# Routing in six pieces between gatings on VectorE, query fill on ScalarE, joint stack loads, and two combine products a burst step

## The chip, the cores and the metric

One Trainium2 chip (trn2), 8 cores, each with its own 1,024 of the 8,192 token rows; nothing passes between cores. The metric is the device time of the slowest core in microseconds.

## The reference

For 32 sequences of 256 tokens of width 128:

```
xn  = layernorm(x)
q, k, v = xn @ Wq.T, xn @ Wk.T, xn @ Wv.T          # 16 heads of 8
# causal window of 64 keys, the first 63 given (last_k_init, last_v_init)
attn = softmax(q . k_window / sqrt(8)) . v_window;  attn = attn @ Wo.T
scores = sigmoid(xn @ gate_w.T)                     # 32 experts in 8 groups of 4
sc = scores + gate_bias;  group score = sum of the 2 best of a group
4 best groups kept, the 8 best experts in them chosen by sc
w = scores of the chosen / their sum * 2.5
routed = sum_e w_e * (silu(xn @ w_gate_e.T) * (xn @ w_up_e.T)) @ w_down_e.T   # 64 hidden units each
shared = silu(xn @ sh_gate.T) * (xn @ sh_up.T) @ sh_down.T
out = x + attn + routed + shared
```

## The kernel before, in words

A core has two blocks of 512 tokens (two sequences each). The experts are taken as 17 pairs (16 of two routed experts, the last the shared one); pair and block make a unit, 34 units, n = 2 x pair + block. A unit is: `gate` (L695) and `up` (L714) on TensorE, each three products of 512 columns (`product`, L586: weights and data are split into a high and a low fp32r part) into one of three PSUM banks in turn; `silu` (L958) on ScalarE; the gating product of the two on VectorE (`hidden_up`, L1187); for a routed pair `combine_broadcast` (L681), which spreads the combine weights into the bank pC, and the product with it on VectorE (`hidden_weighted`, L1199); `high` (L966) on ScalarE and `low` (L513) on GpSimd, the two parts of the hidden values; and `down` (L726), three products that add into the block's output bank. gate(n) waits for the gating of unit n - 2, up(n) for SiLU n - 1, a broadcast for the weighting before it, since pC is one bank.

The first six units (`EARLY`) go otherwise: ScalarE copies the up bank (`up_copy`, L953) and GpSimd multiplies (`early_hidden`, L507), while VectorE does the routing in one run (L1265 to L1269, functions from L1108). It ends in MRP; `combine_rows` (L670) transposes that at unit 8.

Attention: queries and keys are split in three bf16 parts (`front_part1`, `front_rest`, `front_part2`, `front_part3` on ScalarE, VectorE and GpSimd), stored to DRAM so that every head has 48 rows of (part pairing, dimension), and loaded back as stacks QS and KS (48 of 128 partitions; `load_stacks`, L417). Other rows of the stacks hold a one-hot pattern (`fill_queries`, L1045) and the window's mask (`fill_keys`, L1052), written by VectorE before the loads. Per block there are 16 `max_scores` (L642), two a unit from unit `MAX_FROM`, whose maxima VectorE takes (`maxima`, L1169); they are split, transposed (`max_rows`) and put into QS by DMA. One unit later, at `ATT_AT`, comes the burst: eight steps u of `scores` for the next step (L735), exponentials on ScalarE (L980) and `weigh` (L751), with down products, the broadcasts of eight units and their VectorE products between. Three `normalise` pieces (L1209) on VectorE follow, and `project_out` (L773).

The order is written out by hand: per unit, tables say what lies beside it (`V_AT`, `ROWS_AT`, `MAX_FROM`, `weighted_at`, `down_at`; L76 to L132), and each engine's program runs the units in the order of n. Every engine takes its own instructions in order; SP issues all loads and stores but the expert weights from chunk 2 on, which ScalarE issues (L851). The queue of SP, in order: inputs, key rows of the window's start, parts of block 0, stacks of block 0, residual, parts of block 1, maxima rows, stacks of block 1. `max_scores` waits for the loads of its own sequence (`NSTK`) and for the key rows (s_kis).

## Time and profile before

| what | us |
|---|---|
| median of 3 runs (163.94 to 165.86) | 165.07 |
| profiled execution, time | 166.07 |
| its span on the slowest core, core 1 | 164.3 |
| spans of cores 0 to 7 | 159.1, 164.3, 162.8, 159.2, 161.1, 159.7, 161.5, 159.1 |
| busy on core 1: TensorE / VectorE / ScalarE / GpSimd | 138.7 / 122.1 / 95.8 / 87.0 |

The rows below are of core 1 where no other core is named. Times are microseconds from the start of the core's span, unless marked ns. PE is TensorE, DVE VectorE, ACT ScalarE, POOL GpSimd, SPq the queue of SP that issues DMAs. Matmul ends are modelled, so back-to-back ones overlap in the rows.

### The profile page before, as it was taken

How to read it: one execution, taken by the hardware profiler on the slowest of the kernel's cores; microseconds unless marked ns; L12 is line 12 of the kernel's file. 1: busy time of each engine (PE TensorE's matmuls, PEld its weight loads, DVE VectorE, ACT ScalarE, POOL GpSimd, SP SyncE). 2: the span in 40 equal slices, each digit the busy share in tenths (PEclk: the TensorE clock that was granted, in tenths of full speed). 3: DMA queues.
4: the chain of work that ended last, by engine and by line, in shares of the span. 5: the costliest groups of instructions: out<-in, count | busy, mean ns of one | idle time of the engine just before them, and what ended most of it. 6: DMA issues, size and time to landing. Idle time of an engine off the chain costs nothing.

```text
span 164.3 us, 3824 instructions; the slowest of 8 cores (159.1 to 164.3 us)
## 1 busy us (share of the span) xinstructions
PE 138.7 (84%) x1490; PEld 101.9 (62%) x1490; DVE 122.1 (74%) x260; ACT 95.8 (58%) x175; POOL 87.0 (53%) x84
## 2 busy tenths in 40 slices
PE   6585999970399999989399869999999999699981
PEld 6474868740277666756277656667677767477750
DVE  5899999999929977885433986985788344447993
ACT  8973498980075553545868735423352766887830
POOL 8696769980056449339456534163091355366630
PEclk9955799997559999999999987999999999999999
DMA  4910329589999932003002989930010000000003
GB/s 133 240 35 0 96 48 341 88 168 125 126 125 196 393 104 80 4 0 108 0 6 69 128 80 143 129 97 0 0 54 0 0 12 0 4 4 4 2 4 128
DMA packets 17264, 13.44 MB, mean 82 GB/s; under 512 B 6495, under 2 KB 14814, under 8 KB 17246
## 3 DMA queue, kind: packets, MB, share of 16 engines
q1 hardware_dynamic: 16238, 10.64, 36.7%
q10 hardware_dynamic: 1008, 2.56, 5.8%
q8 instruction: 12, 0.20, 0.5%
q14 instruction: 6, 0.05, 0.2%
HBM read 9.27 MB, written 3.77 MB: 79 GB/s over the span
## 4 chain that ended last, share of the span: by engine, by line
PE 50%; DVE 36%; issue 5%; DMA 5%; SPq 1%; POOL 1%; ACT 0%; DVEq 0%
PE pR L588 7%; PE pR L589 6%; PE pR L590 6%; PE pC L692 5%; PE pF L655 5%; PE pO L588 4%; DVE KS L1058 4%; PE pR L769 4%; DVE RD L1229 3%; PE pF L746 3%; PE pO L589 3%; PE pO L590 3%; DVE HID L1207 3%; DMA QS<-MT 2%; DMA X<-x 2%
## 5 line engine op out<-in xcount | busy, mean ns | idle before, releaser
L516 POOL TENSOR_TENSOR HL<-HID,HH 128x512 fp32r<-128x512 f32 x34 | 43.8, 1287 | 49.3 <-ACT HH L972 49.3
L964 ACT ACTIVATE SG<-pR 128x512 f32<-128x512 f32 x28 | 16.7, 598 | 40.0 <-PE pR L590 39.9
L588 PE MATMUL pR<-xh,gu_hi 128*128 128x512 f32 x68 | 32.7, 481 | 8.0 <-DVE HID L1197 7.6
L1197 DVE TENSOR_TENSOR HID<-pR,SG 128x512 f32<-128x512 f32 x28 | 19.2, 690 | 20.0 <-issue 13.1
L1207 DVE TENSOR_TENSOR HID<-HID,pC 128x512 f32<-128x512 f32 x32 | 21.8, 681 | 10.9 <-PE pC L692 10.9
L589 PE MATMUL pR<-xl,gu_hi 128*128 128x512 f32 x68 | 27.7, 407 | 0.0
L590 PE MATMUL pR<-xh,gu_lo 128*128 128x512 f32 x68 | 27.4, 403 | 0.0
L972 ACT ACTIVATE HH<-HID 128x512 fp32r<-128x512 f32 x34 | 21.5, 633 | 9.8 <-DVE HID L1207 4.3
L1173 DVE TENSOR_REDUCE NM<-pF 128x4 f32<-128x512 f32 x32 | 20.5, 684 | 2.6 <-PE pF L655 2.5
L588 PEld LDWEIGHTS pR<-xh,gu_hi 128*128 128x128 f32 x68 | 13.6, 200 | 11.0 <-issue 8.0
L980 ACT ACTIVATE PT<-pF 128x512 f32<-128x512 f32 x32 | 17.3, 594 | 3.0 <-PE pF L746 3.0
L588 PE MATMUL pO<-HH,d_hi 128*128 128x512 f32 x34 | 17.1, 504 | 0.0
L692 PE MATMUL pC<-CTP,SEL 96*128 96x512 bf16 x32 | 12.4, 389 | 5.4 <-DVE HID L1207 5.3
L590 PEld LDWEIGHTS pR<-xh,gu_lo 128*128 128x128 f32 x68 | 13.2, 194 | 3.3
L493 POOL TENSOR_TENSOR gu_lo<-w_raw,gu_hi 128x512 fp32r<-128x512 f32 (+1 forms) x9 | 11.3, 1251 | 6.8 <-ACT gu_hi L865 6.8
L589 PEld LDWEIGHTS pR<-xl,gu_hi 128*128 128x128 f32 x68 | 13.4, 198 | 2.3
L589 PE MATMUL pO<-HL,d_hi 128*128 128x512 f32 x34 | 13.7, 402 | 0.0
L590 PE MATMUL pO<-HH,d_lo 128*128 128x512 f32 x34 | 13.6, 401 | 0.0
L746 PEld LDWEIGHTS pF<-QS,KS 128*128 128x128 bf16 x256 | 9.0, 100 | 5.3 <-issue 5.0
L746 PE MATMUL pF<-QS,KS 128*128 128x64 bf16 x256 | 10.6, 196 | 1.3 <-DMA QS<-MT 1.3
L655 PEld LDWEIGHTS pF<-KS,QS 128*64 128x64 bf16 x256 | 7.8, 112 | 6.1 <-issue 6.1
L769 PE MATMUL pR<-PT,V 128*32 128x64 f32 x512 | 10.9, 228 | 0.0
(140 smaller groups left out, 236.4 us busy)
## 6 DMA issues: line engine op xcount, KB each, us to landing
w_raw<-w_experts ACTq DMA_DIRECT2D x6, 384.0 KB, 4.8
QS<-q_dram SPq DMA_DIRECT2D x4, 384.0 KB, 12.2
KS<-k_dram SPq DMA_DIRECT2D x4, 384.0 KB, 13.9
KS<-k_dram SPq DMA_DIRECT2D x4, 288.0 KB, 12.3
w_raw<-w_experts SPq DMA_DIRECT2D x2, 384.0 KB, 6.6
q_dram<-QP SPq DMA_DIRECT2D x2, 384.0 KB, 5.1
k_dram<-KP SPq DMA_DIRECT2D x2, 384.0 KB, 6.0
X<-x SPq DMA_DIRECT2D x2, 256.0 KB, 3.8
```

The source lines that it names most:

```text
L516: pool.tensor_tensor(HL[:, n % HH_SLOTS, :], HID[:, n % HID_SLOTS, :], HH[:, n % HH_SLOTS, :].bitcast(f32), ALU.subtract).then_inc(s_hl, 1)
L588: nc.tensor.matmul(dst, hi, m_hi, start=start, stop=False)
L589: nc.tensor.matmul(dst, hi, m_lo, start=False, stop=False)
L590: return nc.tensor.matmul(dst, lo, m_hi, start=False, stop=stop)
L692: nc.tensor.matmul(pC[:, :], SEL[:, j * P:(j + 1) * P], CTP[:, b * TB:(b + 1) * TB], start=True, stop=True).then_inc(s_cb, 1)
L746: last = nc.tensor.matmul(dst[:, i * WIN:(i + 1) * WIN], KS[:, w % 2, h, s, (w // 2) * P:(w // 2 + 1) * P], QS[:, h, q0:q0 + WIN], start=T ...
L769: last = nc.tensor.matmul(dst[32 * g:32 * g + 32, cols], V[:, u, v0:v0 + HG * DH], p, start=i % 2 == 0, stop=i % 2 == 1)
L972: nc.scalar.activation(HH[:, n % HH_SLOTS, :], HID[:, n % HID_SLOTS, :], copy).then_inc(s_hh, 1)
L980: nc.scalar.activation(PT[:, k % 4, :], front("s", b, k)[:, :], ACT.Exp).then_inc(used("s", b, k)[0], 1)
L1173: v.tensor_reduce(NM[:, t, hg * HG:(hg + 1) * HG], front("max", b, k)[:, :].rearrange("p (h r) -> p h r", h=HG), AX.X, ALU.max, negate=Tru ...
L1197: v.tensor_tensor(HID[:, n % HID_SLOTS, :], up_bank(n)[:, :], silu_at(n), ALU.mult).then_inc(s_h1, 1)
L1207: v.tensor_tensor(h, h, pC[:, :], ALU.mult).then_inc(s_hid, 1)
```

## The change

- The gating product of every unit is on VectorE; `up_copy` and `early_hidden` go. The routing is cut into six functions, and one follows the gating of each of the units 0 to 5. `route_scores` stays ahead of the units.
- `fill_queries` moves to ScalarE, at its start, in two halves; the selection matrix moves behind SiLU 1 and is written by one copy over 96 partitions after three small ones. VectorE does two key fills ahead of `front_low`. GpSimd zeroes half of V ahead of rstd and half after part 3.
- SP stores each part as it is done. A part of the keys goes to all its rows (4 DMAs in all), a part of the queries likewise. The stacks of block 0 are loaded for both sequences at once, behind one semaphore; rows of queries and of the odd keys are then 1 KB pieces, not 512 bytes. The window's key rows are loaded after them, then block 1's parts are stored, ahead of the residual's load.
- The first burst is at unit 18, the maxima start at 8 and 19, the values at 3 and 27. In a burst, two broadcasts lie in a step until none is left; the first weighting is ahead of the unit's gating, and all three normalisations are behind the weightings. `BURST_LAG` 3 lets a down product come a step earlier.
- With the tables so worked out: units 9 to 17 weight one unit each, the burst eight (units 9 to 16) with eight down products (before: 10 to 17 with seven); the second burst weights the same units and has seven down products and a tail of three (before six and four).

The diff, cut to its core:

```diff
-    PAIRS = [(0, 3), (3, 5), (5, 6)]
+    NPART = 3
+    Q_ROWS = ((slice(0, 3),), (slice(3, 5),), (slice(5, 6),))
+    K_ROWS = ((slice(0, 4, 3), slice(5, 6)), (slice(1, 5, 3),), (slice(2, 3),))
...
-    EARLY = 6
...
-    ATT_AT = {19: 0, 33: 1}
+    ATT_AT = {18: 0, 33: 1}
...
-    BURST_LAG = 4
+    BURST_LAG = 3
...
-    V_AT = {6: (0, 0), 7: (0, 1), 28: (1, 0), 29: (1, 1)}
-    ROWS_AT = {8: [("c", 0)], 17: [("m", 0)], 29: [("m", 1)]}
-    MAX_FROM = {9: 0, 20: 1}
+    V_AT = {3: (0, 0), 4: (0, 1), 27: (1, 0), 28: (1, 1)}
+    ROWS_AT = {8: [("c", 0)], 16: [("m", 0)], 28: [("m", 1)]}
+    MAX_FROM = {8: 0, 19: 1}
...
-        NSTK = (3, 4)
+        NSTK = (2 + SEQ, 3 + 1)
...
@@ sync
+            def store_rows(dst, parts, a, rows, sem):
+                for r in rows:
+                    n = len(range(r.start, r.stop, r.step or 1))
+                    sp.dma_start(dst[:, r, :],
+                                 parts[:, a:a + 1, :].broadcast_to([P, n, parts.shape[2]])).then_inc(sem, 16)
+            def store_parts(b):
+                for a in range(NPART):
+                    sp.wait_ge((s_p1, s_p2, s_p3)[a], 2 * b + 1)
+                    store_rows(q_dram[b], QP, a, Q_ROWS[a], s_pst[b])
+                    sp.wait_ge((s_p1, s_p2, s_p3)[a], 2 * b + 2)
+                    store_rows(k_dram[b], KP, a, K_ROWS[a], s_pst[b])
...
+            def load_stacks(b, s0, s1):
+                own = slice(s0 * L, s1 * L)
+                sem = s_stk[b][s0]
+                keys = stacked(k_dram[b])
+                sp.dma_start(QS[0:M_ROW, :, own], stacked(q_dram[b])[:, :, own]).then_inc(sem, 16)
+                for s in range(s0, s1):
                     sp.dma_start(KS[0:M_ROW, 0, :, s, WIN:L],
+                                 keys[:, :, s * L:(s + 1) * L - WIN]).then_inc(sem, 16)
+                sp.dma_start(KS[0:M_ROW, 1, :, s0:s1, :].rearrange("p h s r -> p h (s r)"),
+                             keys[:, :, own]).then_inc(sem, 16)
...
-            store_repeated(ki_dram, kip, s_kid)
-            store_query_parts(0)
-            store_key_parts(0)
+            for a in range(NPART):
+                store_rows(ki_dram, kip, a, K_ROWS[a], s_kid)
+            store_parts(0)
+            sp.wait_ge(s_pst[0], 16 * NPST)
+            sp.wait_ge(s_qfill, 2)
             sp.wait_ge(s_kmask, KEY_FILLS)
+            load_stacks(0, 0, SEQ)
             load_key_init()
-            sp.wait_ge(s_qfill, 2)
-            load_stacks(0)
+            store_parts(1)
             sp.wait_ge(*filled("x", NBLK - 1))
             for b in range(NBLK):
                 sp.dma_start(XR[:, b, :], x_t[b]).then_inc(s_xr, 16)
-            store_query_parts(1)
-            store_key_parts(1)
             max_rows(0)
-            load_stacks(1)
+            sp.wait_ge(s_pst[1], 16 * NPST)
+            for s in range(SEQ):
+                sp.wait_ge(*ready("s", 0, 2 * NQ * (s + 1) - 1))
+                own = slice(s * L, (s + 1) * L)
+                sp.dma_start(QS[M_ROW:M_ROW + 3, :, own], QS[M_ROW + 3:M_ROW + 6, :, own]).then_inc(s_stk[1][s], 16)
+                load_stacks(1, s, s + 1)
...
@@ gpsimd
             pool.wait_ge(s_mask, 5)
+            pool.memset(V[:, 0:NU // 2, :], 0.0).then_inc(s_vz, 1)
...
-            pool.memset(V[:, 0:6, :], 0.0).then_inc(s_vz, 1)
             weights_low(0)
             weights_low(1)
-            pool.memset(V[:, 6:, :], 0.0).then_inc(s_vz, 1)
             front_part3(0, 0)
             front_part3(0, 1)
-            for n in range(EARLY):
-                early_hidden(n)
+            pool.memset(V[:, NU // 2:NU, :], 0.0).then_inc(s_vz, 1)
...
@@ tensor, max_scores and the burst
-                if k % (NT * NG // SEQ) == 0:
+                if k == 0 or b > 0 and k % (NT * NG // SEQ) == 0:
...
                     for u in range(NU):
-                        for w in casts[u + 1:u + 2]:
-                            combine_broadcast(w)
                         if down_at[n][u:u + 1] not in ([], [None]):
                             down(down_at[n][u])
+                        for w in casts[2 * u + 1:2 * u + 2]:
+                            combine_broadcast(w)
                         if u + 1 < NU:
                             scores(b, 2 * u + 2)
                             scores(b, 2 * u + 3)
+                        for w in casts[2 * u + 2:2 * u + 3]:
+                            combine_broadcast(w)
                         weigh(b, u)
...
@@ scalar
+            def fill_queries(h0, h1):
+                act.wait_ge(s_ident, 2)
+                nc.scalar.activation(QS[:, h0:h1, :].rearrange("p h (c q) -> p (h c) q", q=WIN),
+                                     ident[:, MASK_ROW:P].rearrange("p (a q) -> p a q", a=1)
+                                     .broadcast_to([P, (h1 - h0) * NT * 2, WIN]), copy).then_inc(s_qfill, 1)
...
-            selection()
+            fill_queries(0, H // 2)
+            fill_queries(H // 2, H)
...
                 silu(n)
-                if n < EARLY:
-                    up_copy(n)
+                if n == 1:
+                    selection()
...
@@ vector
-            fill_queries(0, 13)
             front_variance(0)
             front_variance(1)
             front_norm(0)
             front_shift(1)
-            fill_queries(13, H)
             fill_keys(0)
+            fill_keys(1)
             front_low(0)
             front_low(1)
-            fill_keys(1)
...
             route_scores()
-            route_groups()
-            route_group_mask()
-            route_experts()
-            route_weights()
+            routing = (route_groups, route_top_groups, route_group_mask, route_experts, route_weights, route_parts)
             for n in range(UNITS):
...
-                if n >= EARLY:
-                    hidden_up(n)
-                for i, w in enumerate(weighted_at[n]):
+                first_weighted = 1 if n in ATT_AT else 0
+                for w in weighted_at[n][:first_weighted]:
                     hidden_weighted(w)
-                    if n in ATT_AT and i == BURST_WEIGHTED - 3:
-                        normalise(ATT_AT[n], 0)
+                hidden_up(n)
+                for w in weighted_at[n][first_weighted:]:
+                    hidden_weighted(w)
+                if n < len(routing):
+                    routing[n]()
...
-                    for piece in range(1, NP):
+                    for piece in range(NP):
                         normalise(ATT_AT[n], piece)
```

## Rows read from the trace of the kernel before

**Rows 1.** Timeline of TensorE (start, length, line, shapes, idle before); core 1, then core 0.

```profile
43.67 0.77 PE L588 MATMUL pR<-xh,gu_hi 128*128 128x512 f32 x1 [7.64 <-DVE HID L1197]
...
48.74 0.84 PE L655 MATMUL pF<-KS,QS 128*64 128x128 bf16 x16
...
42.80 0.64 PE L655 MATMUL pF<-KS,QS 128*64 128x128 bf16 x16 [1.83 <-DMA KS<-k_dram]
```

**Rows 2.** Timeline of VectorE during the routing, then of GpSimd beside it.

```profile
26.01 1.27 DVE L1118 TENSOR_TENSOR pmax<-SB_ 128x128 f32<-128x128 f32 x1
...
33.58 0.23 DVE L1124 TENSOR_TENSOR GS<-g 128x64 f32<-128x64 f32 x1
...
42.84 1.28 DVE L1197 TENSOR_TENSOR HID<-pR,SG 128x512 f32<-128x512 f32 x2
...
25.64 7.82 POOL L511 TENSOR_TENSOR HID<-HID 128x512 f32<-128x512 f32 x6
```

**Rows 3.** Timeline of the front: VectorE, ScalarE, GpSimd.

```profile
9.13 3.23 DVE L1048 COPY QS<-identb 128x1536 bf16<-128x1536 bf16 x1
...
14.49 1.27 DVE L1094 TENSOR_TENSOR xl<-pF,xh 128x512 fp32r<-128x512 f32 x2
...
15.69 1.21 DVE L1058 COPY KS<-maskb 128x4096 bf16<-128x4096 bf16 x1
...
2.15 5.75 ACT L949 ACTIVATE SEL<-ident 32x2048 bf16<-32x2048 f32 x3
...
23.55 0.60 ACT L964 ACTIVATE HID<-pR 128x512 f32<-128x512 f32 x1
...
9.14 2.81 POOL L544 MEMSET V<- 128x3264 f32 x1
...
23.54 2.15 POOL L505 TENSOR_TENSOR KP<-QKF,KP 128x512 bf16<-128x512 f32 x1
```

**Rows 4.** Timeline of SP's queue, core 1, then core 0.

```profile
25.71 1.60 SPq L406 DMA_DIRECT2D k_dram<-KP  x3
...
31.17 0.30 SPq L425 DMA_DIRECT2D QS<-q_dram  x1
...
28.92 0.30 SPq L425 DMA_DIRECT2D QS<-q_dram  x1
```

**Rows 5.** DMA packets in windows of 1 us, from 30, 38 and 41 us.

```profile
DMA packets 936, 0.13 MB, mean 132 GB/s; under 512 B 920, under 2 KB 936, under 8 KB 936
...
DMA packets 282, 0.11 MB, mean 113 GB/s; under 512 B 224, under 2 KB 282, under 8 KB 282
...
DMA packets 226, 0.11 MB, mean 114 GB/s; under 512 B 4, under 2 KB 226, under 8 KB 226
```

**Rows 6.** Timeline of TensorE in the first burst, then one row of VectorE.

```profile
79.11 0.63 PE L746 MATMUL pF<-QS,KS 128*128 128x64 bf16 x16 [1.26 <-DMA QS<-MT]
...
82.17 0.38 PE L692 MATMUL pC<-CTP,SEL 96*128 96x512 bf16 x1 [1.53 <-DVE HID L1207]
...
86.32 0.39 PE L692 MATMUL pC<-CTP,SEL 96*128 96x512 bf16 x1
...
88.40 0.39 PE L692 MATMUL pC<-CTP,SEL 96*128 96x512 bf16 x1
...
89.78 0.39 PE L692 MATMUL pC<-CTP,SEL 96*128 96x512 bf16 x1
...
95.96 0.39 PE L692 MATMUL pC<-CTP,SEL 96*128 96x512 bf16 x1 [1.94 <-DVE HID L1207]
...
100.40 0.65 PE L769 MATMUL pR<-PT,V 128*32 128x64 f32 x32
...
88.90 0.69 DVE L1207 TENSOR_TENSOR HID<-HID,pC 128x512 f32<-128x512 f32 x1 [1.39 <-PE pC L692]
```

**Rows 7.** Windows: length; busy PE, PEld, DVE, ACT, POOL; granted clock; DMA share, GB/s.

```profile
43.70:49.50 5.80, 5.80 (x33) 4.25 (x33) 2.41 (x5) 3.20 (x6) 2.29 (x2) 0.53 1.30 123
...
104.00:138.40 34.40, 34.36 (x248) 24.38 (x248) 23.65 (x41) 16.09 (x35) 14.03 (x13) 1.00 0.18 30
```

More of the change, by code:

```diff
@@ L296, in attention_and_experts @@
         s_dve = sem("dve_chain")
-        NSTK = (3, 4)
+        NSTK = (2 + SEQ, 3 + 1)
         KEY_FILLS = 4
-        NPST = 2 * len(PAIRS)
+        NPST = sum(len(rows) for rows in Q_ROWS + K_ROWS)
         HALF = HG * DH // 2
@@ L431, in load_stacks @@
                     sp.dma_start(KS[0:M_ROW, 0, :, s, WIN:L],
-                                 keys[:, :, s * L:(s + 1) * L - WIN]).then_inc(s_stk[b][s], 16)
-                    sp.dma_start(KS[0:M_ROW, 1, :, s, :], keys[:, :, own]).then_inc(s_stk[b][s], 16)
+                                 keys[:, :, s * L:(s + 1) * L - WIN]).then_inc(sem, 16)
+                sp.dma_start(KS[0:M_ROW, 1, :, s0:s1, :].rearrange("p h s r -> p h (s r)"),
+                             keys[:, :, own]).then_inc(sem, 16)
@@ L435, in load_key_init @@
             def load_key_init():
-                sp.wait_ge(s_kid, 16 * len(PAIRS))
+                sp.wait_ge(s_kid, 16 * len(sum(K_ROWS, ())))
                 for s in range(SEQ):
@@ L501, in front_part3 @@
             def front_part3(b, i):
-                parts = (QP, KP)[i]
                 pool.wait_ge(s_p2, 2 * b + i + 1)
-                pool.tensor_tensor(parts[:, 2, :], QKF[:, i, :], parts[:, 1, :], ALU.subtract).then_inc(s_p3, 1)
-            def early_hidden(n):
-                pool.wait_ge(s_sg, n + 1)
-                pool.wait_ge(s_uc, n + 1)
-                pool.tensor_tensor(HID[:, n, :], HID[:, n, :], silu_at(n), ALU.mult).then_inc(s_em, 1)
+                pool.tensor_tensor(part(i, 2), QKF[:, i, :], part(i, 1), ALU.subtract).then_inc(s_p3, 1)
             def low(n):
@@ L893, in front_part1 @@
                     act.wait_ge(s_pst[b - 1], 16 * NPST)
-                nc.scalar.activation((QP, KP)[i][:, 0, :], before_bank["qk"[i], b][:, :], copy,
+                nc.scalar.activation(part(i, 0), before_bank["qk"[i], b][:, :], copy,
                                      scale=QK_SCALE[i]).then_inc(s_p1, 1)
@@ L899, in front_part2 @@
                 act.wait_ge(*read("qk"[i], b))
-                nc.scalar.activation((QP, KP)[i][:, 1, :], QKF[:, i, :], copy).then_inc(s_p2, 1)
+                nc.scalar.activation(part(i, 1), QKF[:, i, :], copy).then_inc(s_p2, 1)
             def front_router():
@@ L1147, in route_experts @@
                 link(last)
+            def route_experts():
                 for t in range(NTA):
```

75 lines of the change are left out of this document (22 added, 53 removed).

## The prediction

> **What bounds the kernel now.** I read the page's utilisation and chain first, then each core's first and last use of the lines that mark a stage, then the timeline of each engine, then the DMA by microseconds.
>
> Four stretches are to be seen on the slowest core, core 1. (a) Up to 43.7 us VectorE sets the pace. It does the whole routing in one run, after which TensorE, which had been idle for 7.64 us, starts unit 8 [rows 1]. (b) From the first block maxima (48.74 us on core 1) the units run to the first burst at 79.11 [rows 1, 6], 30.4 us later. (c) The first burst lasts until 101.05 us, when the last of its eight weighting products ends: 21.9 us, with two stalls of TensorE on VectorE, 1.53 and 1.94 us [rows 6]. (d) From 104 to 138.4 TensorE is busy for 34.36 of 34.40 us at the full clock [rows 7]: what is added there is paid in full. Then comes the second burst, and VectorE's normalisations end the kernel.
>
> One thing is not on the page. On core 0 the first block maxima do not wait for VectorE at all but for the stack loads: 1.83 us idle, ended by a DMA into KS, at 42.80 [rows 1]. Core 1 hides this since its routing was later. So two things end close together there, routing and stack loads, and moving one early leaves the other.
>
> **The change, part by part.** The profiled execution has a span of 164.3 us and a time of 166.07, so 1.8 lie around the span; the median of the runs is 165.07, 1.0 below the profiled one. I reckon on core 1 against 166.07 and take off 1.0 at the end.
>
> *1. Routing in pieces, gating of all units on VectorE.* While GpSimd does its six early gating products (7.82 us), a VectorE product of 128x128 takes 1.27 us; just after, one of 128x64 takes 0.23 [rows 2]. The six products from 26.01 to 33.58 us each wait for one GpSimd operation: 7.6 us that alone would be 1.5. The routing from 26.01 to the first gating at 42.84, 16.8 us, becomes 10.7. VectorE gets six gatings, 0.64 each by the pair of them in 1.28 us [rows 2], 3.8. The first SiLU, now at 23.55 behind a table load [rows 3], comes about 2.4 us earlier (point 2), the first gating at 21.8, and the last piece ends at 21.8 + 10.7 + 3.8 = 36.3. GpSimd's low parts of the third weight chunk now fall beside pieces four and five; they add 0 to 2 us (one operation's length each), I take 0.5. After two more gatings TensorE does unit 8 and the transposes, and stands before the block maxima at about 39.5 us; bounds 38.5 and 41.5. ScalarE loses six copies, which cost nothing now.
>
> *2. The front.* VectorE's second query fill held it for 3.23 us at 9.13, most of it waiting for a memset that ran for 2.81; it goes, and a key fill of 1.21 comes [rows 3]. On ScalarE the three selection copies of 32x2048 took 5.75 us [rows 3], 1.9 each; at that rate an element two fills of 128x4096 cost 3.6 each, 7.2. The weights' high part thus starts 1.5 us later, the normalisation on ScalarE 0.3 later, since it had been waiting for VectorE. The low parts of x ended at 15.15 and 15.76 (two in 1.27 from 14.49 [rows 3]); the first of them releases the first projection. With one fill for another VectorE is free at 11.6, and the first waits for ScalarE's high part, about 12.0: it ends at 12.6 or so. I take 2.4 us earlier; bounds 0 (ScalarE late by the whole saving) and 3.2 (the whole fill). A memset of half of V, 1.9 us by the rate of the row, now stands ahead of rstd. I cost it at 0, since rstd waits for VectorE's variance and the mask steps ahead of it no longer lie beside VectorE's first fill; without that cover up to 1.9. The selection moves behind SiLU 1 on ScalarE, 2.6 us while VectorE is in its first two pieces: SiLU 2 comes 1 us before it is needed; without that cover the routing is 1 us later, which point 4 hides.
>
> *3. Stores by part, then loads.* The third part of the keys ended at 25.69 on GpSimd (23.54 + 2.15 [rows 3]), stretched to 2.15 by key fills and products of VectorE, which now are past or fall before it; a like operation alone takes 1.2, and the query's beside it gains 0.6. With the front 2.4 earlier and 1.6 of stretching gone it ends at 21.7. Until now the three key stores were issued at 25.71, behind three query stores, and the load went out at 31.17, 5.5 us after the third part [rows 4]; now six of the seven stores are on their way before it, and the last, of 128 KB, needs some 3.3 with its issue (3.9 from the last issue to the load now, with 1.5 MB of stores in the queue). Loads issued: 25.0; bounds 24 and 27.5 (no gain on the front). SP no longer issues the key rows while it waits; they and the stores of block 1 stand behind the loads.
>
> *4. The loads themselves.* This is the term that decides. Now the first maxima need all of both sequences and the key rows that are issued behind them, where they needed one sequence and had the key rows already. Bytes: 2 x 0.39 MB queries, as much for the odd keys, 2 x 0.29 even keys, hence 2.16 MB, 0.2 key rows, 0.39 MB of expert weights from ScalarE's queue within the time: 2.75 MB. The trace gives rates by size of piece, all into 48 partitions: 128-byte pieces at 132 GB/s, a microsecond of mainly 384-byte ones 282 pieces at 113 GB/s, one of 512-byte ones 226 at 114 [rows 5]. A piece of four times the size takes about four times as long: bytes are the limit, not pieces. A 1 KB piece into these partitions is not in the trace. If bytes limit, it moves at some 135 GB/s; if pieces do, at about 250 a microsecond, 256 GB/s. I take 165 for the 1 KB ones, nearer the byte end: 1.57 MB 9.5 us, even keys 5.2, key rows 1.7, weights 1.0, sum 17.4. With 1 us to the first piece and 0.5 at the end, the first maxima start at 25.0 + 18.9 = 43.9; on the slowest of eight cores 44.5. By bytes alone (135 GB/s) it is 46.6, by pieces 41.1. As a check, core 0 issued at 28.92 and got one sequence (with the weights, and part of the second) at 42.80 [rows 1, 4]: 1.44 MB and more in 13.9 us.
>
> The Trainium skill has two rules on this. "DMA: Bandwidth & Descriptors", "Why small descriptors are slow", charges some three bus cycles a packet, beside 16 beats for 512 bytes: 1 KB would be 8% faster a byte, and the maxima would start at 45.8. The rows don't bear it out, since the 128-byte pieces were the fastest a byte. "SBUF — State Buffer", "Door 1", says that partitions 0 to 63 reach only 8 of 16 ports, 217 GB/s: with 1 KB pieces at that rate the maxima would start at 42.2. Every rate in rows 5 is well below it, so no run here shows that limit.
>
> So TensorE waits from 39.5 to 44.5, and most of what point 1 gained is hidden behind it. Gain at the first maxima: 48.7 - 44.5 = 4.2 us. TensorE has then been idle for 5 us; after its 7.6 us idle the next 5.8 us ran at a granted clock of 0.53, mostly the 1.2 GHz level [rows 7]. VectorE covers half of that in these units: I charge 1.0 (0 to 2).
>
> *5. Units 8 to 17 in place of 9 to 18 up to the burst.* Ten units either way, eight with maxima. Unit 8 has no weighting, and one unit with a down product becomes one without: 1.0 us less (0.7 for the down product, see next, and part of a VectorE product). The chain from the last maxima to the burst (maxima, rows, DMA) is the same.
>
> *6. The burst.* A step with down product takes 2.08 us from broadcast to broadcast, one without 1.38 [rows 6], so a down product is 0.70. From a broadcast at 88.40 to its VectorE product is 0.50, it takes 0.69 [rows 6], and the next broadcast follows some 0.06 later: 1.25 for one, and two in a step 2.5. The steps 0 to 3 of the first burst hold two (the last one): TensorE's own work, 2.3, is below it, so 2.55 each, 10.3; steps 4 to 6 without broadcast some 1.95 each, the last 1.3 (no scores), ahead of them 1.5 (scores 0.6, broadcast 0.2, up 0.7) and 0.2 of waiting: 19.2 for 21.9. The stall of 1.94, a product queued behind the first normalisation, goes with its stretch at the low clock; the 1.53 shrinks, since the first weighting no longer stands behind the gating. Late next is the pairing itself. Gain 2.7 with one down product more done.
>
> *7. After it.* One unit more lies between the bursts (14 for 13): two products of 0.70 and a broadcast, 1.6 us, in the stretch that TensorE fills. The second burst pairs its broadcasts in its first steps too and takes a down product from the tail; by the same sum its fourth weighting, which starts the three normalisations that end the kernel, is 0.2 later. Bounds -1 and +1: VectorE's copies and products there may or may not wait for GpSimd.
>
> Sum: -4.2 + 1.0 - 1.0 - 2.7 + 1.6 + 0.2 = -5.1 us; 166.07 - 5.1 - 1.0 = 160.0 us.
>
> **Rivals.** *A, pieces are the limit.* 1 KB pieces go at 256 GB/s and the maxima start at 41.1, little after TensorE is there. For it: 1,536 of 4,608 pieces are gone, and microseconds with 250 to 280 pieces are common. Against it: the like byte rates of 128, 384 and 512 bytes. TensorE hardly idles, so the 1.0 for the clock goes too: 160.0 - 3.4 - 1.0 = 155.6.
> *B, the joint wait costs more than it gives; slower than before.* Both sequences and the key rows are one condition. At the slowest rate seen, 113 GB/s, 2.75 MB take 24.3 us, and issued at 27.5 (the key part held up by VectorE on GpSimd) they land at 53.3: 8.8 later than forecast, 168.8 us. It decides from 49.6 us for the start of the maxima, 5.1 after the forecast. For it: other cores load at the same moment. Against it: such a rate is seen only in stretches.
> *C, the paired broadcasts do not pay.* The normalisation pieces come later, or the broadcast loop takes 1.6 in place of 1.25: burst as long as before, 162.7 us.
> *D, the front does not move up,* because the fills on ScalarE are longer than by the selection's rate: loads 2.4 later, 162.4; with C, 165.1, no change.
>
> **How the numbers follow.** Forecast 0.45, A 0.25, B 0.07, C 0.1, D 0.08, C with D 0.05. Faster by more than 1%, which is about what a measurement can tell, is below 163.4 us: the forecast, A, C and D with 0.06 off for their upper edges, 0.82; within 1% that 0.06 and C with D, 0.11; slower B, 0.07. Range: from A with the best of point 7, 154.5, to loads by bytes alone with 2 of the burst's 2.7 lost, 164.0.
>
> **What would show it.** Right: small products of the first piece near 0.25 us; stack loads issued near 25 us; TensorE idle before the first maxima, ended by a DMA into KS or QS, at 43 to 46 us; burst 19 to 20 us with no stall behind a normalisation; one unit more between the bursts. Wrong: maxima that wait for combine rows or VectorE, 1 KB pieces at over 220 GB/s, a burst step above 2.8 us, or low parts of x later than 14.5 us.

## The result, and the profile after

The changed kernel is slower: 171.66 us, median of 4 runs, against 165.44 for the kernel before on the same chip, a ratio of 1.040 (95% interval 1.035 to 1.045). I had predicted 160.0, and 154.5 to 164.0 as the range. Each ratio below is to the fast executions of the kernel before that were measured together with the run; with runs 6 to 9 only two of thirteen were fast (161.76 and 163.43 us), hence their wide intervals.

The view of the cores' spans (core: span, mean granted clock):

```profile
core 0: 170.0 us, clock 0.933
core 1: 167.9 us, clock 0.933
...
core 5: 167.6 us, clock 0.939
```

The eight cores now lie within 2.4 us of each other, those of the kernel before within 5.2. The slowest is core 0; the rows below are its own.

TensorE's timeline: the transposes of the combine rows, then the first block maxima, for [rows 1]:

```profile
37.42 0.61 PE L664 MATMUL pF<-identb,MRP 128*96 128x128 bf16 x8
46.60 0.64 PE L642 MATMUL pF<-KS,QS 128*64 128x128 bf16 x8 [8.57 <-DMA KS<-ki_dram]
```

SP's queue ahead of it, for [rows 4]:

```profile
21.49 0.35 SPq L399 DMA_DIRECT2D k_dram<-KP  x1
23.66 0.33 SPq L418 DMA_DIRECT2D QS<-q_dram  x1
24.03 2.08 SPq L420 DMA_DIRECT2D KS<-k_dram  x2
26.15 3.26 SPq L422 DMA_DIRECT2D KS<-k_dram  x1
29.46 6.40 SPq L429 DMA_DIRECT2D KS<-ki_dram  x2
```

The loads go out at 23.66, earlier than I had dared to say (25.0); the routing is done and the transposes of the combine rows end at 38.0; then TensorE stands for 8.57 us until the last of the queue, the key rows, has landed. All eight cores start here between 45.2 and 46.6 us. In the kernel before they started between 42.8 and 48.7 [rows 1]: the slowest core gained 2.1, core 0 lost 3.8.

The first burst, for [rows 6]: two broadcasts of its early steps, then its last steps but one:

```profile
83.70 0.39 PE L679 MATMUL pC<-CTP,SEL 96*128 96x512 bf16 x1 [0.39 <-DVE HID L1196]
...
86.65 0.39 PE L679 MATMUL pC<-CTP,SEL 96*128 96x512 bf16 x1 [0.39 <-DVE HID L1196]
...
92.49 0.64 PE L733 MATMUL pF<-QS,KS 128*128 128x64 bf16 x16
93.06 0.65 PE L756 MATMUL pR<-PT,V 128*32 128x64 f32 x32
93.64 0.50 PE L575 MATMUL pO<-HH,d_hi 128*128 128x512 f32 x1
93.97 0.39 PE L576 MATMUL pO<-HL,d_hi 128*128 128x512 f32 x1
94.20 0.39 PE L577 MATMUL pO<-HH,d_lo 128*128 128x512 f32 x1
94.43 0.64 PE L733 MATMUL pF<-QS,KS 128*128 128x64 bf16 x16
100.33 0.97 PE L756 MATMUL pR<-PT,V 128*32 128x64 f32 x28 [5.25 <-issue]
```

From one such broadcast to the like one a step later are 2.95 us. The stall of 1.94 us on a product behind the normalisation is gone, as forecast. There is a new one of 5.25 us that this view doesn't explain: "issue" means that TensorE waited for nothing that the profile shows. The exponentials that weigh(6) reads were ready (ScalarE's timeline):

```profile
92.93 1.09 ACT L972 ACTIVATE PT<-pF 128x512 f32<-128x512 f32 x2 [0.34 <-PE pF L733]
```

It is there on all eight cores, 4.4 to 5.3 us long. I call this idle stretch dry: TensorE has nothing to wait for and does nothing. The burst took 27.5 us from the first scores at 76.54 to the end of its last weighting at 104.0; before it was 21.9.

The bill, core 0 after against core 1 before (span 170.0 against 164.3): first maxima -2.1, from there to the burst -0.4 (29.9 for 30.4), burst +5.5, between the bursts +2.5 (39.9 for 37.35), from the second burst on +0.2. Sum +5.7, the whole difference.

### The profile page after: what moved, and what is told of

The parts are those of the page before. It is cut to its first block, busy times and chain, and to the rows that moved or that the text cites. A ratio compares the mean times of both kernels' runs of the same rounds, so it can differ in the third digit from the quotient of the medians.

```text
span 170.0 us, 3824 instructions; the slowest of 8 cores (167.6 to 170.0 us)
## 1 busy us (share of the span) xinstructions
PE 140.5 (83%) x1490; PEld 101.5 (60%) x1490; DVE 113.1 (67%) x264; ACT 95.4 (56%) x172; POOL 75.8 (45%) x78
## 4 chain that ended last, share of the span: by engine, by line
PE 53%; DVE 12%; ACT 10%; DMA 9%; issue 6%; SPq 6%; POOL 2%; DVEq 0%; ACTq 0%
DMA KS<-ki_dram 8%; PE pR L575 7%; PE pR L576 7%; PE pR L577 7%; PE pO L575 5%; PE pF L642 5%; PE pR L756 4%; PE pC L679 4%; ACT QS L936 4%; PE pO L577 3%; PE pO L576 3%; DVE HID L1196 3%; SPq L429 2%; DVE RD L1218 2%; PE pF L733 2%
## 5 line engine op out<-in xcount | busy, mean ns | idle before, releaser
L956 ACT ACTIVATE SG<-pR 128x512 f32<-128x512 f32 x34 | 20.2, 596 | 54.2 <-PE pR L577 54.1
L1186 DVE TENSOR_TENSOR HID<-pR,SG 128x512 f32<-128x512 f32 x34 | 23.4, 690 | 15.6 <-PE pR L577 7.9
L1165 DVE TENSOR_REDUCE NM<-pF 128x4 f32<-128x512 f32 x32 | 20.5, 683 | 11.7 <-PE pF L642 11.7
L577 PE MATMUL pR<-xh,gu_lo 128*128 128x512 f32 x68 | 27.5, 404 | 0.0
L642 PE MATMUL pF<-KS,QS 128*64 128x128 bf16 x256 | 11.3, 237 | 8.6 <-DMA KS<-ki_dram 8.6
L642 PEld LDWEIGHTS pF<-KS,QS 128*64 128x64 bf16 x256 | 8.6, 120 | 14.8 <-issue 14.8
L575 PE MATMUL pO<-HH,d_hi 128*128 128x512 f32 x34 | 16.3, 479 | 0.0
L756 PEld LDWEIGHTS pR<-PT,V 128*32 128x32 f32 x512 | 8.6, 117 | 7.9 <-issue 7.5
```

What stands on the lines that cost most here:

```text
L575: nc.tensor.matmul(dst, hi, m_hi, start=start, stop=False)
L577: return nc.tensor.matmul(dst, lo, m_hi, start=False, stop=stop)
L642: last = nc.tensor.matmul(dst[half * WIN:(half + 1) * WIN, i * P:(i + 1) * P], QS[:, h, q0:q0 + WIN], KS[:, half, h, s, c * P:(c + 1) * P] ...
L756: last = nc.tensor.matmul(dst[32 * g:32 * g + 32, cols], V[:, u, v0:v0 + HG * DH], p, start=i % 2 == 0, stop=i % 2 == 1)
L956: nc.scalar.activation(silu_at(n), gate_bank(n)[:, :], ACT.Silu).then_inc(s_sg, 1)
L1165: v.tensor_reduce(NM[:, t, hg * HG:(hg + 1) * HG], front("max", b, k)[:, :].rearrange("p (h r) -> p h r", h=HG), AX.X, ALU.max, negate=Tru ...
```

## The experiments

Two theories had to be tested: that the first maxima pay for one joint wait (point 4), and what the 5.25 us are.

**1. Key rows ahead.** Since the key rows released the maxima, they go first again, as before:

```
+            load_key_init()
             sp.wait_ge(s_pst[0], 16 * NPST)
             sp.wait_ge(s_qfill, 2)
-            sp.wait_ge(s_kmask, KEY_FILLS)
             load_stacks(0, 0, SEQ)
-            load_key_init()
```

> The changed kernel with its initial key rows put into SP's queue ahead of the wait for block 0's part stores, as in the kernel before; nothing else. In the changed kernel the first maxima started at 45.2 to 46.6 us on the eight cores, released each time by these rows, which SP issued last (29.46, 6.40 us of issuing). Theory A (bytes): all stack bytes and the key rows have to land before the first maxima, and what counts is how many of them are moved while the DMA engines would otherwise be idle (21.9 to 23.7 us): the rows, about 0.39 MB or 3 us at 130 GB/s, gain at most those 1.8 us; first maxima at 43.5 to 45, the time 1 to 2.5 us shorter (169 to 170.5). Rival (latency of the last issue: rows wait for SP alone): first maxima released by a stack load no later than 41, the time 5 us shorter. In both the stall of 5.25 us in the first burst stays at about 5.

Measured: 172.17 us, ratio 1.047 (1.041 to 1.052), first maxima at 45.4 to 47.2. Neither theory held. On core 0 the key rows were issued at 21.92, but the first stack load then went out at 24.57, 0.9 later than in the changed kernel; the last one, issued at 27.39, landed 19.4 us later, at 46.8, and released the maxima at 46.86. This order in the queue is worth nothing. The dry stretch was 2.5 to 4.7 us on four cores and 5.0 to 5.8 on the others.

**2. Stacks by sequence.** The same, and one load, semaphore and wait for each sequence:

```
-            load_stacks(0, 0, SEQ)
+            for s in range(SEQ):
+                load_stacks(0, s, s + 1)
...
-        NSTK = (2 + SEQ, 3 + 1)
+        NSTK = (3, 3 + 1)
...
-                if k == 0 or b > 0 and k % (NT * NG // SEQ) == 0:
+                if k % (NT * NG // SEQ) == 0:
```

> As the run with the key rows first, and block 0's stacks are loaded one sequence after the other (512-byte pieces again, a semaphore for each), so that the first maxima wait for half of the bytes. Theory A (the joint wait costs): sequence 0 is about 1.06 MB, 8 us at 130 GB/s from 23.7 us, so it has landed by 34 us, before TensorE is through with the combine rows at 38; first maxima at 38 to 38.5 on every core, 7 to 8.5 us earlier than in the changed kernel; the time 5.5 to 8.5 us shorter, 163 to 166, provided that sequence 1 (16.3 us after 23.7 = 40 us) is there for unit 10's maxima. Rival B (the 1 KB pieces pay by themselves): 512-byte pieces move slower, first maxima not before 42 and a second wait at sequence 1's maxima; time within 2 us of the changed kernel. The stall in the first burst stays at 4 to 6 us wherever block 1's loads lie beneath it; the theory of a late instruction fetch leaves its size open, as the burst stands the same way to its loads.

Measured: 165.89 us, ratio 1.007 (1.003 to 1.010): 5.8 us shorter than the changed kernel (5.5 by the ratios). TensorE's timeline, core 0:

```profile
38.34 0.96 PE L665 MATMUL pF<-identb,MRP 128*96 128x128 bf16 x8
39.23 0.41 PE L643 MATMUL pF<-KS,QS 128*64 128x128 bf16 x8
41.17 0.41 PE L643 MATMUL pF<-KS,QS 128*64 128x128 bf16 x8 [1.53 <-ACT CTP L931]
...
92.41 0.21 PE L734 MATMUL pF<-QS,KS 128*128 128x64 bf16 x1 [5.16 <-issue]
```

The maxima start right behind the transposes and no longer wait for a DMA, not even for the second sequence; next in line is ScalarE's copy of the combine rows, 1.5 us. The windows from the first stack load to 38 us show why the pieces of 1 KB brought nothing (length; busy PE, PEld, DVE, ACT, POOL with their counts; granted clock; DMA share; GB/s). The changed kernel, core 0:

```profile
23.70:38.00 14.30, 11.54 (x57) 8.02 (x57) 13.79 (x69) 8.11 (x22) 2.73 (x6) 1.00 1.11 119
```

This run, core 0:

```profile
24.60:38.00 13.40, 11.43 (x49) 7.85 (x49) 12.43 (x62) 7.10 (x20) 1.97 (x2) 0.91 1.00 128
```

Both windows mix sizes: 1.1 of 1.7 MB were in pieces of 1 KB in the first, as much in pieces of 512 bytes in the second. Nearly unmixed are these stretches, the first two of the changed kernel with 1 KB, the third of this run with 512 bytes:

```profile
24.60:29.00 4.40, 4.40 (x26) 3.13 (x25) 4.23 (x31) 2.58 (x9) 0.00 (x0) 1.00 0.97 144
36.00:40.00 4.00, 1.62 (x13) 1.06 (x11) 2.30 (x4) 3.53 (x7) 1.19 (x2) 1.00 1.11 128
...
32.50:36.00 3.50, 1.59 (x7) 1.02 (x6) 3.29 (x8) 0.52 (x2) 1.23 (x2) 0.95 1.22 135
```

128 to 144 GB/s against 135: the larger piece brought next to nothing. And the 5 us of idle TensorE in the burst stayed, here ahead of the last of sixteen score products, which has no wait of its own.

**3. The joint wait in the kernel before.** The edit the other way round: block 0's stacks in the kernel before by one load and one wait.

> The kernel before with the changed kernel's loads of block 0's stacks alone: 1 KB pieces, one load for both sequences, and a single wait ahead of the first maxima. In the changed kernel these loads, with the key rows behind them, were all there 21.5 to 22.9 us after the first issue; without the key rows that is about 19.9 us. Theory (the joint wait costs, whatever else is changed): first maxima at 48 to 51.5 us on each core (issued at 28.9 to 31.2) instead of 42.8 to 48.7, released by a stack load; time 1.5 to 4 us longer than the kernel before: 166.5 to 169. Rival (larger pieces are moved faster, so that both sequences land by 45): the time within 1 us of the kernel before or shorter.

Measured: 171.54 us, ratio 1.044 (1.039 to 1.049). The maxima started at 48.9 to 53.1, idle until a DMA into KS (core 7):

```profile
53.04 1.06 PE L663 MATMUL pF<-KS,QS 128*64 128x128 bf16 x16 [9.88 <-DMA KS<-k_dram]
```

The direction is the theory's; the size is 7.2 us where I had allowed 4. So this part alone costs the kernel before more than the whole change does (6.2).

**4. No loads beneath the burst.** The theory for the 5.25 us came from the view of the DMA queues. Besides SP's and ScalarE's data there are twelve packets of 16 KB of the kind "instruction" on queue q8. The DMA of the changed kernel from 96 to 98 us:

```profile
DMA packets 448, 0.24 MB, mean 119 GB/s; under 512 B 13, under 2 KB 447, under 8 KB 447
...
q1 hardware_dynamic: 447, 0.22, 103.1%
q8 instruction: 1, 0.02, 5.6%
```

From 90 to 96 us there is none, only block 1's stack loads (q1 at 117.5% of the engines' time). TensorE's records (matmuls, weight loads and its own waits) number 3,042; divided by twelve that is 253 between packets. The Trainium skill, "Runtime: NRT & Kernel Launch", "Instruction fetch mechanics", says that an engine's program is refilled in blocks of 16 KiB, 256 instructions, by its own DMA queue, the next while the current one executes, and that crossing a boundary is mostly hidden. The packet size and the spacing of this trace agree with that; whether it is hidden was the question.

```
                 sp.dma_start(QS[M_ROW:M_ROW + 3, :, own], ...).then_inc(s_stk[1][s], 16)
-                load_stacks(1, s, s + 1)
```

> The changed kernel without the loads of block 1's stacks beneath the first burst (their three DMAs for each sequence are left out, so block 1's attention is computed from block 0's stacks; only the copy of the query rows of maxima stays). Theory I (instruction fetch): TensorE's instructions come in packets of 16 KB over the same DMA engines; in the changed kernel one such packet began at 96.8 us, 12 us after the one ahead of it, with some 450 recorded TensorE operations between them where 240 is the mean, and TensorE stood idle from 95.07 to 100.33 us. Without the loads the packets come every 220 to 280 operations, the idle stretch ahead of weigh(6) is under 0.6 us, the burst takes 20 to 21 us instead of 27.4, the clock stays full through it, and the time is 5 to 8 us shorter: 163.5 to 166.5. Rival II (a wait for a semaphore which the profile names issue: the scores' exponentials, the up product of unit 18, the attention bank): the idle stretch stays at 4.5 to 5.5 us at the same instruction, and the time within 1.5 us of the changed kernel.

Measured: 165.24 us, ratio 1.005 (1.002 to 1.008), 6.4 us shorter than the changed kernel (5.8 by the ratios). This kernel leaves block 1's stacks out and so computes its attention from block 0's. No idle stretch over 0.56 us in the burst on any core, and where weigh(6) had waited:

```profile
95.54 0.64 PE L732 MATMUL pF<-QS,KS 128*128 128x64 bf16 x16
96.11 0.65 PE L755 MATMUL pR<-PT,V 128*32 128x64 f32 x32
96.69 0.50 PE L574 MATMUL pO<-HH,d_hi 128*128 128x512 f32 x1
```

The burst took 20.6 us. And the packet, from 90 to 92 us, came alone:

```profile
DMA packets 1, 0.02 MB, mean 8 GB/s; under 512 B 0, under 2 KB 0, under 8 KB 0
...
q8 instruction: 1, 0.02, 3.8%
```

**5. The stream shifted.** If the loads delay instructions, the place where TensorE runs dry is a place in its program and not in its work.

```
                     if b == 0:
+                        for _ in range(100):
+                            pe.wait_ge(s_wf, 16)
```

> The changed kernel with 100 more TensorE waits (all long met) ahead of the first maxima, where TensorE is idle anyway, so that every later instruction of TensorE lies 100 places further on in its stream. Theory I (late fetch of instructions): the boundary at which TensorE ran dry falls 100 instructions, about one step of the burst, earlier in the work: the idle stretch moves from ahead of weigh(6) to ahead of the scores or products of a step earlier, at about 92 to 94 us, or breaks into two; its size may change by 1 to 2 us either way, and so the time by up to 2 us. Rival II (a semaphore): the idle stretch is at the same instruction, ahead of weigh(6), and as long. If the first maxima are not later than 46.6 us the added waits cost nothing themselves.

Measured: 169.85 us, ratio 1.032 (1.026 to 1.037). TensorE's records grew by 50, not 100: the waits went two to an instruction. TensorE's timeline on core 5:

```profile
92.45 0.64 PE L736 MATMUL pF<-QS,KS 128*128 128x64 bf16 x16
93.02 0.63 PE L759 MATMUL pR<-PT,V 128*32 128x64 f32 x26
97.27 0.43 PE L759 MATMUL pR<-PT,V 128*32 128x64 f32 x6 [3.61 <-issue]
```

TensorE stopped inside a group of 32 products of which only the first waits for anything. From there to weigh(6) are 6 products with their weight loads, the down product (6 records) and sixteen scores with theirs: 50 records, exactly the shift. The time is 1.8 us shorter, and the expected shift by 100 was one by 50; the theory of the semaphore, with the stretch ahead of weigh(6), is out. Counting TensorE's records from the start gives the same picture in ten kernels; eight cores each ("issued" is the time from the issue of block 1's first stack load to the due point):

```
kernel                  packet due (record, us)   issued    packet began        dry after record   idle, us
changed                 1229, 88.4 to 90.7        2.9 ago   5.9 to 6.9 later    1467 on all 8      4.5 to 5.4
key rows ahead          1229, 88.6 to 91.1        2.9 ago   3.6 to 7.1 later    1467 on all 8      2.6 to 5.9
by sequence             1229, 81.8 to 84.0        2.8 ago   5.8 to 7.8 later    1467 on all 8      4.2 to 5.6
shifted by 50           1229, 87.4 to 89.5        2.0 ago   2.5 to 4.5 later    1467 on all 8      1.7 to 3.8
before, new burst (8)   1229, 83.8 to 91.1        3.1 ago   4.5 to 5.7 later    1467 on all 8      2.5 to 3.6
old burst (7)           1238, 86.9 to 89.4        2.1 ago   0.0 to 1.3 later    not dry            0
before                  1238, 84.9 to 90.0        2.0 ago   0.3 to 2.0 later    not dry            0
no loads (4)            1229, 89.2 to 91.3        -         0.1 or less         not dry            0
late loads (6)          1229, 81.8 to 82.9        later     0.2 or less         not dry            0
before, no loads (9)    1238, 83.3 to 87.0        -         0.6 or less         not dry            0
```

"Due" is the record at which the packet began when the loads were left out: 1229 in the changed kernel, 1238 in the kernel before. Runs 7 and 8, which have no such twin, are put to the kernel with the same order of the burst. The idle time is taken between the starts of two records, 0.1 to 0.2 more than the profile's.

The sum comes out. Without the loads TensorE is through with record 1467 some 4.7 us after the start of record 1229. In all 40 traces that ran dry, it went on 1.3 to 1.9 us after the packet had ended. In the changed kernel the packet began 5.9 to 6.9 us late and took 1.6 to 1.8: TensorE can go on 9.3 to 10.1 us after the due point, 4.5 to 5.4 too late.

**6. The loads later.** The run by sequence, with block 1's loads behind the burst's last scores and its maxima two units later:

```
-                sp.wait_ge(*ready("s", 0, 2 * NQ * (s + 1) - 1))
+                sp.wait_ge(*ready("s", 0, 2 * NQ * SEQ - 1))
...
-    MAX_FROM = {8: 0, 19: 1}
+    MAX_FROM = {8: 0, 21: 1}
```

> The run by sequence (165.89 us), and block 1's stack loads wait for the last scores of the first burst instead of the last ones of their own sequence, so that none of them lies beneath the burst's middle; block 1's maxima begin at unit 21 instead of 19 and their rows go out at unit 30 instead of 28. Theory I (instruction fetch late under these loads): the idle stretch of 4.0 to 5.4 us in the burst is gone on every core, the burst from its first scores takes about 20.4 us, and nothing waits long at unit 21, as sequence 0's load (issued at about 87) has landed by 97; time 4 to 6.5 us shorter, 159.5 to 162, faster than the kernel before by 1.5 to 3%. Rival (the time only moves: the loads now stand between the burst and the maxima, or the fetches starve TensorE there): a wait of 3 us or more at unit 21 or 25, time 163.5 to 166.

Measured: 168.86 us, ratio 1.039 (1.015 to 1.062). Both happened. No core ran dry, the burst took 20.6; but at unit 21 every core waited 4.4 to 5.9 us for the load:

```profile
100.28 1.06 PE L643 MATMUL pF<-KS,QS 128*64 128x128 bf16 x16 [4.42 <-DMA KS<-k_dram]
```

I had let 10 us pass for a sequence; it took 13. So both the theory's first part (no dry stretch) and the rival's wait came; the 5 us had moved, and the time is some 3 us above that of run 2.

**7. The old burst in the changed kernel.** One broadcast a step, the first normalisation between the weightings, as before.

> The changed kernel with the burst's order of the kernel before (one combine broadcast a step, ahead of the down product, BURST_LAG 4, unit 18's gating ahead of the weightings, the first normalise behind the sixth of them). What the pairing is worth by itself, beside the stall: in the changed kernel the burst took 27.4 us with 5.25 us of stall and the half clock after it, about 20.5 without, and 21.9 in the kernel before. Theory I (the stall comes of block 1's loads and of the stretch in which no broadcast slows TensorE's use of instructions): with the old order TensorE goes through its instructions more slowly in the burst's second half, the late packet costs 1 to 4 us, or is hidden beneath the wait for the normalised rows; the time 168 to 171.5. Rival (the pairing alone brought the stall): no idle stretch over 1 us but the old waits; time 166 to 167.5. If neither order matters: 171.7 again, stall 5 us.

Measured: 166.38 us, ratio 1.023 (1.013 to 1.033); spans 162.6 to 164.3 for 167.6 to 170.0. That is the time of the rival, by which the pairing brought the stall; the theory had 168 to 171.5. The two old waits are back and the dry stretch is gone (core 4):

```profile
79.90 0.38 PE L679 MATMUL pC<-CTP,SEL 96*128 96x512 bf16 x1 [1.53 <-DVE HID L1194]
93.69 0.39 PE L679 MATMUL pC<-CTP,SEL 96*128 96x512 bf16 x1 [1.94 <-DVE HID L1194]
```

The packet began at record 1239 to 1321, at most 1.3 us late, where it is 5.9 to 6.9 in the changed kernel. So the wait of 1.94 us, at record 1421, is not what hides it: on all eight cores the packet had ended before that wait began. What the old order changed is the packet's lateness. It falls due 2.1 us after the first of the loads is issued, not 2.9.

**8. The new burst in the kernel before.** The converse.

> The kernel before with the burst's order of the changed kernel alone (two broadcasts a step in the first steps, BURST_LAG 3, the first weighting ahead of unit 19's gating, all of normalise behind the weightings). My prediction put a step with two broadcasts at 2.55 us and both bursts' order at -2.7 us for the first; the changed kernel showed 2.95 us for such a step. Theory of the term mis-sized: the first burst without a stall takes 20.4 us for 21.9, and the time is 1 to 2 us shorter if no packet of instructions comes late: 163 to 164.5. With theory I on top (block 1's loads begin behind the fourth step as before): a stretch ahead of weigh(5) to weigh(7) with no wait that the profile shows, of 2 to 5 us, and the time 165.5 to 169. Rival (the order pays as I forecast): 161.5 to 162.5.

Measured: 167.72 us, ratio 1.029 (1.010 to 1.047): slower by at least 1%. The dry stretch came with the order of the burst, after record 1467 again, 2.3 to 3.4 us on all eight cores; on core 0 in the midst of a step's sixteen scores:

```profile
89.60 0.32 PE L746 MATMUL pF<-QS,KS 128*128 128x64 bf16 x5
93.34 0.77 PE L746 MATMUL pF<-QS,KS 128*128 128x64 bf16 x11 [3.42 <-issue]
```

So it takes both, the loads (run 4) and the new order of the burst (runs 7 and 8).

**9. The kernel before without the loads.**

> The kernel before without the loads of block 1's stacks (left out; block 1's attention is computed from block 0's stacks). Did the kernel before pay for late packets of instructions too? There one packet came 390 recorded operations behind the one ahead of it, in the loads, and the next 139 behind that, and TensorE waited 1.94 us for a gating product (HID) behind them. Theory I: spacing goes back to 200 to 310 operations; the wait of 1.94 us was for the normalised rows and stays, so the time falls by 0 to 1.5 us only, against 6.4 us in the changed kernel: the loads were nearly free before and are not after. Rival (the loads cost both kernels the same, through the clock or contention with the weights' loads): the time falls by 4 to 6.5 us here too.

Measured: 163.71 us, ratio 1.008 (0.998 to 1.018): no gain that can be told. Its bursts took 22.0 us on average, as with the loads: there the loads had been free.

**10, 11. What is left if both costs are taken back.** The changed kernel with the stacks by sequence (run 2) and the old burst (run 7):

> The changed kernel with the two parts taken back that cost it: stacks of block 0 by sequence with the key rows first (the run by sequence: 5.8 us shorter), and the old order of the burst (the old-burst run: no idle stretch without a wait, some 4 to 5 us shorter). If both costs are separate: 171.7 - 5.8 - 5 = 161, first maxima from 39.2 to 41.4 us on each core, the burst 21.9 us with its two old waits of 1.5 and 1.9 us, no dry stretch; faster than the kernel before by 1.5 to 3.5%. Rival (the burst now lies 7 us earlier towards its loads and TensorE runs dry again, at its 1467th recorded operation, or the gain at the first maxima is lost behind ScalarE's copy of the combine rows and in the later stages): 163.5 to 166, no faster than the kernel before.

Measured: 160.65 us, ratio 0.977 (0.973 to 0.981), faster than both kernels. Spans 155.0 to 158.8; no dry stretch; first maxima right behind the transposes at 38.1 to 39.5. What remains of the change here is the routing in pieces, the front, the stores by part, and the burst one unit earlier. That last part separately:

> The same, with the first burst at unit 19, as in the kernel before, instead of 18 (block 1's maxima from unit 20, its rows and values one unit later). My prediction had the extra unit behind the burst at +1.6 us against -1.0 ahead of it. Theory (as predicted): 0 to 0.6 us shorter than the same kernel with the burst at 18. Rival (the place of the burst matters by the packets of instructions: the waits of 1.5 and 1.9 us in the burst lie at other places of TensorE's stream): TensorE dry for 1 to 4 us again ahead of its 1467th recorded operation, time 1 to 4 us longer.

Measured: 161.99 us, ratio 0.988 (0.983 to 0.992). The burst at unit 18 is better by 1.3 us, where I had it 0 to 0.6 worse. No dry stretch in either, so the rival falls as well. On the mean of the eight cores a unit more ahead of the burst costs 3.9 us (34.5 for 30.6 from the first maxima to the burst), a unit less behind it saves 2.3 (37.9 for 40.2), and the burst itself is 0.6 shorter (20.7 for 21.3). Why the unit ahead costs so much more than the 1.0 of point 5 stays open.

## Why the prediction was wrong

The time was 11.7 us above the forecast, outside the range, and on the other side of no change. By its points:

1. *Routing in pieces:* right. Small products at 0.22 to 0.28 us, last piece at 35.9 (forecast 36.3), TensorE ready at 38.0 on core 0 and 38.2 to 39.5 on the others (39.5; bounds 38.5 to 41.5).
2. *Front:* right. First low part of x ends at 12.3 (12.6).
3. *Loads issued:* 23.7 for 25.0 (bounds 24 to 27.5), better than the best bound.
4. *The loads:* wrong in size. The maxima started at 46.6 for 44.5, although the loads went out 1.3 us earlier: 22.9 us from issue to maxima where I had 19.5. I took 165 GB/s for pieces of 1 KB, between two mechanisms; they moved at 128 to 144. And 3.42 MB passed in that time, not 2.75: some 0.6 MB of block 1's stores went through beside the key rows, which the sum had left out. The gain on the slowest core was 2.1 us, not 4.2. Under this lies a choice that I did not price: the joint wait. By run 2 it costs 5.8 us here, and by run 3 7.2 us in the kernel before. I reckoned on core 1 alone, which had been latest because of VectorE; four other cores of the kernel before started at 42.8 to 44.5, and for them even the forecast start was no gain. Rival B had named the mechanism, with 49.6 us as the point from which it decides; it gave it 0.07. By itself the term, at 2.1 us of gain, would not have made the kernel slower.
5. *Units 8 to 17, and the clock:* right as a sum, 29.9 us from the maxima to the burst for 30.4.
6. *The burst:* here the prediction failed, and with it the sign. The forecast was 19.2 us for 21.9, a gain of 2.7; it measured 27.5. One part is the size of a step. With two broadcasts it took 2.95 us, not 2.55: the broadcast loop of 1.25 does not overlap the step's own work of 1.7 but stands ahead of it. Without any loads the burst was 20.6 us, so the new order gains 1.3 and not 2.7, and 1.0 of this is the clock: the old order takes 20.9 where the clock stays full (run 10, core 4). The second burst took 0.8 more (18.4 for 17.6), which the stretch behind it gave back (from its end to the kernel's 7.5 us on seven cores, before 8.2 to 8.4). So far that is rival C. The other part is the step that failed: the sum of the burst was made of the engines' own work and waits, and put block 1's stack loads beneath it at nothing, without a reason. They cost nothing in the kernel before (run 9) and 6.4 us here (run 4), through the packet of instructions that comes 5.9 to 6.9 us late. No rival held this.
7. *After the burst:* right. A unit more costs 1.6 us: from burst to burst 38.9 to 39.0 on cores 2 and 7 of the changed kernel and on all eight of run 5, for 37.35. Core 0 has 39.9 since its clock was at the lower level until 106.1, 2.1 us past the burst, so this too is paid to the dry stretch. (Run 4 has 39.8 without such a stretch, by another wait: `project_out` starts 0.7 us later, behind VectorE's normalisation.) From the second burst on it is +0.2 on core 0.

With the two failed steps undone, the joint wait and the new order of the burst, the kernel runs at 160.65, close to the 160.0 I forecast; that is partly luck, as the forecast's sum had a gain in the burst that was not there and a later start of the maxima than run 10 has.

Did the wait of 1.94 us cover the late packet in the kernel before? Hardly. There the packet began at most 2.0 us late, and had the wait been away, TensorE would have come to record 1467 still 1.5 us or more after the packet's end; it needs 1.3 to 1.9. By this estimate the wait hid 0.4 us at most. In the changed kernel it would have left 3 of the 5 us.

What stays open: why the packet is 6 us late. The Trainium skill, "DMA: Bandwidth & Descriptors", "Queues, rings and completion order", says that each DMA engine turns between its queues packet by packet. By that rule the packet would be delayed by a packet or so of another queue. The changed kernel shows 5.9 to 6.9 us; the 16 KB packet itself took 1.8 us for 1.2 without loads. Two things are seen in the rows. The longer the loads have run when the packet falls due, the later it comes: 2.8 to 3.1 us after their issue it is 3.6 to 7.8 late, 2.0 to 2.1 after it 0.0 to 4.5. (Within the latter run 5 is 2.5 to 4.5 late and the kernel before 0.3 to 2.0, so this time is not all.) And in the changed kernel it began when 0.99 to 1.10 MB had been moved since the issue of this sequence's loads, which are 1.08 MB, as if it stood behind all of them; in the kernel before it began at 0.29 to 0.47 MB. Whether it is the request, the ring or the transfer that waits, no run here tells apart.

## What to carry to other kernels

Read a core's wait next to the same wait on the other cores: where some cores wait for an engine and others for a DMA, an engine made faster gives the latter nothing, and a wait that is widened to twice the bytes costs them all. Before you shorten a dense stretch, look at what else moves beneath it, instruction packets too: a transfer that cost nothing beneath the old order can cost a lot beneath the new one. Large loads beneath the densest stretch of TensorE's program can stop it with nothing to wait for: look for "issue" in its waits and for the kind "instruction" among the DMA queues, and move the loads or leave some slack ahead of the point where TensorE runs dry.

## What I had not expected of the hardware

TensorE ran dry after the same record, the 1467th, in 40 of 40 core traces of five kernels, whatever instruction stood there: inside a group of 32 products, before the last of sixteen, before a weighting. The packet that ought to have come at record 1229 within 0.1 us came up to 7.8 us late under such loads (136 GB/s from 90 to 96 us in the changed kernel, all of it pieces under 2 KB), and in all 40 TensorE went on 1.3 to 1.9 us after it had ended. Pieces of 1 KB moved at 128 to 144 GB/s, pieces of 512 bytes at 135. And the clock was at its lower level, 1.2 GHz, after the dry stretch as after a wait. The windows of the changed kernel, core 0, ahead of the dry stretch, behind it, past the end of the burst, and behind the wait for the first maxima (the number after the five busy times is the granted clock):

```profile
86.30:94.90 8.60, 8.25 (x206) 6.15 (x206) 6.41 (x14) 6.20 (x13) 4.13 (x4) 1.00 0.73 93
100.40:104.00 3.60, 3.60 (x68) 2.51 (x68) 0.00 (x0) 0.00 (x0) 0.00 (x0) 0.50 1.32 120
104.00:106.10 2.10, 2.10 (x15) 1.36 (x17) 1.92 (x7) 0.49 (x1) 0.00 (x0) 0.50 1.10 119
46.60:50.00 3.40, 3.40 (x22) 2.65 (x22) 1.93 (x3) 0.00 (x0) 0.00 (x0) 0.50 0.89 282
```

So a wait that is no one's work is paid twice, once as itself and once in the microseconds behind it: the burst's 5.25 us of idling made it 6.8 us longer than without loads, and the stretch behind it 1.0.
